# Ten feed-forward blocks of a routed decoder layer scheduled from early counts, nine from the final counts

### Which function is being tuned?

```
x = layernorm(x + self_attention(x))           # 16 heads, 4 key/value heads, rotary, causal
x = layernorm(x + cross_attention(x, ctx))     # 16 heads, strided mask
idx = argmax(x @ Wg + bg)                      # 4 experts
h   = gelu(x @ W1[idx] + b1[idx])              # 128 -> 512
y   = h @ W2[idx] + b2[idx]                    # 512 -> 128
x   = layernorm(x + y)
```

### What was edited?

From the counts after 52 tiles (6656 tokens) it works out, for each expert, how many whole blocks of 512 its region already holds. Over four experts these are at least (6656 - 4 x 511 + 511) // 512 = 10. The first ten entries of the block schedule come from a new table made of these counts; the other nine come from the final counts less the blocks already taken. VectorE makes the early table at the start of its step 64 and the final one after its part of block 0. SyncE loads the first rows when the scatters of 52 tiles are done, writes the padding ahead of block 3, and waits for all scatters and padding ahead of block 10.

```diff
+SURE_TILES = 52
+SURE_AT = 64
+SURE = (SURE_TILES * P - EXPERTS * (BLOCK - 1) + BLOCK - 1) // BLOCK
...
-            sp.wait_ge(lat_loaded, 80)
-            sp.wait_ge(S.ends_done, 1)
-            for e in range(EXPERTS):
-                end = sp.value_load(ends_i[0:1, e:e + 1], min_val=e * REGION, max_val=e * REGION + TOKENS)
-                sp.dma_start(xs[bass.ds(end, BLOCK), :].rearrange("(p k) c -> p (k c)", k=BK), padrows[:]).then_inc(padded, 16)
-            sp.wait_ge(S.expert_done, 1)
-            sp.wait_ge(S.sched_done, 1)
+            def load_pads():
+                sp.wait_ge(S.ends_done, 1)
+                for e in range(EXPERTS):
...
+            def entry(j, row, top):
+                table, n = (sure_i, j) if j < SURE else (sched_i, j - SURE)
+                if n == 0:
+                    sp.wait_ge(S.expert_done, 1 if j < SURE else 2)
+                    sp.wait_ge(S.sched_done, 1 if j < SURE else 2)
+                return sp.value_load(table[0:1, row, n:n + 1], min_val=0, max_val=top)
...
             def load(j, k, i):
-                if isinstance(j, int) and j == 0:
+                if j == 0:
+                    sp.wait_ge(lat_loaded, 80)
                     load_weights(0, 0)
+                    for n in range(8):
+                        sp.wait_ge(routed[n], 16 * len(range(n, SURE_TILES, 8)))
+                if j == 3:
+                    load_pads()
+                if j == SURE:
                     for n in range(8):
                         sp.wait_ge(routed[n], 16 * (TILES // 8))
                     sp.wait_ge(padded, 16 * (EXPERTS + SPARE))
...
+            def sure_schedule():
+                after(dve, S.base, SURE_TILES // 4 - 1)
+                end = base[(SURE_TILES // 4 - 1) % 2][0:1, :]
+                chain(tt(sure_i[:, 2, 0:EXPERTS], end, K.ebase[0:1, :], ALU.subtract))
+                chain(V.tensor_scalar(sure_i[:, 2, 0:EXPERTS], sure_i[:, 2, 0:EXPERTS], BLOCK.bit_length() - 1, None, ALU.arith_shift_right))
+                full = sure_f[:, 0, 0:EXPERTS]
+                chain(V.tensor_copy(full, sure_i[:, 2, 0:EXPERTS]))
+                cum, spread = running(sure_f, full, sure_i)
+                dve.wait_ge(S.expert_done, 1)
+                rows(sure_f, sure_i, spread, full, K.jrow[0:1, :])
+                V.memset(taken[:, EXPERTS:EXPERTS + 1], 0.0)
+                chain(V.tensor_scalar(low, cum, float(SURE), None, ALU.min))
+                V.tensor_copy(taken[:, 0:1], low[:, 0:1])
+                chain(tt(taken[:, 1:EXPERTS], low[:, 1:], low[:, 0:EXPERTS - 1], ALU.subtract))
+                chain(V.tensor_scalar(start_, t_[:, 0:1].broadcast_to([1, 32]), float(BLOCK), None, ALU.mult))
+                chain(tt(start_, start_, K.jrow[0:1, :], ALU.add))
...
             def step(t, k, i):
+                if t == SURE_AT:
+                    sure_schedule()
...
-            block_steps(dve, block_step, 2)
+            def block_step_and_schedule(j, k, i):
+                block_step(j, k, i)
+                if j == 0:
+                    schedule()
+
+            block_steps(dve, block_step_and_schedule, 2)
```

More of the change, by code:

```diff
@@ L228, in build @@
         padrows = sb("padrows", [P, BK * ROW])
-        sched_f = sb("sched_f", [1, 8, 32])
-        sched_i = sb("sched_i", [1, 3, 32], I32)
+        sched_f, sure_f = sb("sched_f", [1, 8, 32]), sb("sure_f", [1, 8, 32])
+        sched_i, sure_i = sb("sched_i", [1, 3, 32], I32), sb("sure_i", [1, 3, 32], I32)
+        taken = sb("taken", [1, 2 * EXPERTS + 33])
         ends_i = sb("ends_i", [1, EXPERTS], I32)
@@ L317, in _ @@
                 sp.dma_start(xs[DUMMY + n * BLOCK:DUMMY + (n + 1) * BLOCK, :].rearrange("(p k) c -> p (k c)", k=BK), padrows[:]).then_inc(padded, 16)
-            sp.wait_ge(lat_loaded, 80)
-            sp.wait_ge(S.ends_done, 1)
-            for e in range(EXPERTS):
-                end = sp.value_load(ends_i[0:1, e:e + 1], min_val=e * REGION, max_val=e * REGION + TOKENS)
-                sp.dma_start(xs[bass.ds(end, BLOCK), :].rearrange("(p k) c -> p (k c)", k=BK), padrows[:]).then_inc(padded, 16)
-            sp.wait_ge(S.expert_done, 1)
-            sp.wait_ge(S.sched_done, 1)
+            def load_pads():
+                sp.wait_ge(S.ends_done, 1)
+                for e in range(EXPERTS):
+                    end = sp.value_load(ends_i[0:1, e:e + 1], min_val=e * REGION, max_val=e * REGION + TOKENS)
+                    sp.dma_start(xs[bass.ds(end, BLOCK), :].rearrange("(p k) c -> p (k c)", k=BK), padrows[:]).then_inc(padded, 16)
+            def entry(j, row, top):
[4 more added lines that the diff above has]
+                return sp.value_load(table[0:1, row, n:n + 1], min_val=0, max_val=top)
             def load_weights(j, k):
                 if live(j, BLOCKS):
-                    expert = sp.value_load(sched_i[0:1, 0, bass.ds(j, 1)], min_val=0, max_val=EXPERTS - 1)
+                    expert = entry(j, 0, EXPERTS - 1)
                     after(sp, S.y_ps, j - 4)
@@ L337, in load_rows @@
                 if live(j, BLOCKS):
-                    row = sp.value_load(sched_i[0:1, 1, bass.ds(j, 1)], min_val=0, max_val=DUMMY + (SPARE - 1) * BLOCK)
+                    row = entry(j, 1, DUMMY + (SPARE - 1) * BLOCK)
                     after(sp, S.res_done, j - 4)
@@ L711, in _, with chain, running @@
             tt(bo_b[:], ps1[:, 0:E], bo_b[:], ALU.add).then_inc(S.bo_done, 1)
+            count = [0]
+            def chain(ins):
+                count[0] += 1
+                ins.then_inc(S.sched_v, 1)
+                dve.wait_ge(S.sched_v, count[0])
+            jb = K.jidx[0:1, :].unsqueeze(1).broadcast_to([1, EXPERTS, 32])
+            def running(f, src_, n):
+                upto = f[:, 1, 0:EXPERTS * EXPERTS].rearrange("p (a b) -> p a b", b=EXPERTS)
+                chain(tt(upto, src_.unsqueeze(1).broadcast_to([1, EXPERTS, EXPERTS]),
+                         K.upto[0:1, :].rearrange("p (a b) -> p a b", b=EXPERTS), ALU.mult))
+                cum = f[:, 1, EXPERTS * EXPERTS:EXPERTS * EXPERTS + EXPERTS]
+                chain(V.tensor_reduce(cum, upto, AX.X, ALU.add))
+                spread = f[:, 2:2 + EXPERTS, :]
+                chain(tt(spread, jb, cum.unsqueeze(2).broadcast_to([1, EXPERTS, 32]), ALU.is_ge))
+                chain(V.tensor_reduce(f[:, 7, :], spread[:, 0:EXPERTS - 1].rearrange("p e j -> p j e"), AX.X, ALU.add))
+                V.tensor_copy(n[:, 0, :], f[:, 7, :]).then_inc(S.expert_done, 1)
+                return cum, spread
@@ new lines, in rows @@
+            def rows(f, n, spread, width, start):
+                chain(V.tensor_scalar(width, width, -float(BLOCK), float(REGION), ALU.mult, ALU.add))
+                chain(tt(spread, spread, width.unsqueeze(2).broadcast_to([1, EXPERTS, 32]), ALU.mult))
+                chain(V.tensor_reduce(f[:, 6, :], spread.rearrange("p e j -> p j e"), AX.X, ALU.add))
+                tt(n[:, 1, :], f[:, 6, :], start, ALU.add).then_inc(S.sched_done, 1)
+            t_, tnext, start_ = taken[:, 0:EXPERTS], taken[:, 1:EXPERTS + 1], taken[:, EXPERTS + 1:EXPERTS + 33]
@@ new lines, in _ @@
+            low = taken[:, EXPERTS + 33:2 * EXPERTS + 33]
+            def sure_schedule():
[14 more added lines that the diff above has]
+                chain(tt(start_, start_, K.jrow[0:1, :], ALU.add))
@@ new lines, in schedule @@
+            def schedule():
+                after(dve, S.base, TILES // 4 - 1)
+                end = base[(TILES // 4 - 1) % 2][0:1, :]
+                V.tensor_copy(ends_i[:], end).then_inc(S.ends_done, 1)
+                chain(tt(sched_i[:, 2, 0:EXPERTS], end, K.esub[0:1, :], ALU.subtract))
+                chain(V.tensor_scalar(sched_i[:, 2, 0:EXPERTS], sched_i[:, 2, 0:EXPERTS], BLOCK.bit_length() - 1, None, ALU.arith_shift_right))
+                need, left = sched_f[:, 0, 0:EXPERTS], sched_f[:, 0, EXPERTS:2 * EXPERTS]
+                chain(V.tensor_copy(need, sched_i[:, 2, 0:EXPERTS]))
+                chain(tt(left, need, t_, ALU.subtract))
+                _, spread = running(sched_f, left, sched_i)
+                chain(tt(need, need, tnext, ALU.subtract))
+                dve.wait_ge(S.expert_done, 2)
+                rows(sched_f, sched_i, spread, need, start_)
@@ L890, in _ @@
             steps(dve, step)
[L893 to L923, removed]
             def block_step(j, k, i):
```

### What does the profiler show before the change?

The page is one execution under the profiler, slowest core; times in us unless marked ns, Lnnn a source line. Parts: engine busy times, 40 slices in busy tenths (PEclk is TensorE's granted clock), DMA queues, the critical chain, the costliest instruction groups (busy, mean ns, idle before and its releaser), DMA issues. The chain is left out here.

```text
span 704.4 us, 19290 instructions
## 1 busy us (share of the span) xinstructions
PE 630.4 (89%) x6050; PEld 509.9 (72%) x6050; DVE 550.5 (78%) x2562; ACT 511.1 (73%) x1935; POOL 456.6 (65%) x761
## 2 busy tenths in 40 slices
PE   3789999999999999999999999998735999999960
PEld 2357888888888888888888888887623777777650
DVE  1368999999999999999999999998631556656640
ACT  1579999999999999999999999996302343343320
POOL 2335657777777777778777787875550366666673
PEclk9999999999999999999999999999756999999995
DMA  5101101111111111111111111101026354554210
GB/s 144 40 17 30 36 24 42 35 35 44 32 47 33 42 37 38 42 32 46 33 48 33 33 46 33 39 17 63 13 86 203 111 166 138 145 157 139 77 38 11
DMA packets 44837, 42.72 MB, mean 61 GB/s; under 512 B 8046, under 2 KB 36629, under 8 KB 44738
## 3 DMA queue, kind: packets, MB, share of 16 engines
q1 hardware_dynamic: 40256, 32.97, 16.9%
q0 software_dynamic: 4480, 8.53, 3.7%
q10 hardware_dynamic: 2, 0.00, 0.0%
HBM read 31.06 MB, written 11.20 MB: 60 GB/s over the span
## 5 line engine op out<-in xcount | busy, mean ns | idle before, releaser
L676 ACT ACTIVATE gl<-ps,wr 128x512 f32<-128x512 f32 x76 | 52.1, 687 | 85.1 <-PE ps L538 83.5
L1019 POOL DMA_INDIRECT routed_rows<-x,ipos x64 | 67.6, 1056 | 56.4 <-POOL x L1016 53.1
L1024 POOL TENSOR_TENSOR kx<-qTk,cst 128x512 f32<-128x512 f32 x64 | 66.7, 1042 | 48.1 <-ACT qTk L659 44.7
L1042 POOL DMA_INDIRECT out<-on,ids x76 | 75.1, 989 | 23.3 <-issue 22.7
L538 PE MATMUL ps<-xrT,wr 128*128 128x512 f32 x152 | 70.7, 609 | 0.9 <-DVE xrT L950 0.9
L544 PE MATMUL ps<-wr,gl 128*128 128x128 f32 x608 | 71.3, 275 | 0.1
L544 PEld LDWEIGHTS ps<-wr,gl 128*128 128x128 f32 x608 | 69.5, 192 | 0.8 <-issue 0.5
L646 ACT ACTIVATE pr<-ps,nmx 128x64 f32<-128x64 f32 x256 | 62.8, 372 | 0.0
L636 ACT ACTIVATE pr<-ps,nmx 128x64 f32<-128x64 f32 x256 | 60.1, 330 | 2.2 <-DVE nmx L810 2.2
L1049 POOL TENSOR_TENSOR rstd<-ve,cst 128x4 f32<-128x4 f32 x19 | 19.8, 1040 | 47.6 <-DVE ids L946 27.7
L538 PEld LDWEIGHTS ps<-xrT,wr 128*128 128x128 f32 x152 | 28.3, 196 | 29.9 <-issue 29.9
(11 more groups left out here) (180 smaller groups left out, 2277.1 us busy)
## 6 DMA issues: line engine op xcount, KB each, us to landing
wr<-wpack SPq DMA_DIRECT2D x19, 514.5 KB, 3.5
xr<-routed_rows SPq DMA_DIRECT2D x19, 264.0 KB, 2.9
xT<-xT_in SPq DMA_DIRECT2D x64, 64.0 KB, 2.3
x_in<-x SPq DMA_DIRECT2D x64, 64.0 KB, 2.1
cT<-cT_in SPq DMA_DIRECT2D x64, 64.0 KB, 1.9
routed_rows<-padrows SPq DMA_DIRECT2D x7, 264.0 KB, 2.5
b2b<-b_rows SPq DMA_DIRECT2D x19, 64.0 KB, 3.5
out<-on,ids POOLq DMA_INDIRECT x76, 2.3
```

The source lines that it names most:

```text
L676: nc.scalar.activation(gl[(k - 1) % 2][:, fc, :], hid[fc][:], ACT.Gelu, bias=wr[(k - 1) % 4][:, FF + FC * E + fc:FF + FC * E + fc + 1]).th ...
L1019: Q.indirect_dma_start(xs, bass.IndirectOffsetOnAxis(ipos[s // 4 % 2][:, (s % 4):(s % 4) + 1], 0), x2[s % 8][:], None, bounds_check=DUMMY ...
L1024: tt(kx[s % 2][:].rearrange("p (b g k) -> p b g k", b=2, g=G), qTk[s % 2][:, P:2 * P].rearrange("p (b k) -> p b k", b=2).unsqueeze(2).broa ...
L1042: Q.indirect_dma_start(out, bass.IndirectOffsetOnAxis(ids[kb % 4][:, q:q + 1], 0), on[kb % 4][:, q, :], None, bounds_check=TOKENS - 1, oob ...
```

### What were the times without the change?

| what | before |
|---|---|
| median of three runs | 705.82 us |
| the profiled execution, its own time | 706.2 us |
| its span in the trace | 704.4 us |
| TensorE / VectorE / ScalarE / GpSimd busy, share of the span | 89% / 78% / 73% / 65% |
| mean granted TensorE clock | 0.958 |
| TensorE busy from 520 to 530 us | 0.29 us |
| TensorE busy from 530 to 540 us | 3.42 us |
| TensorE busy from 550 to 660 us | 110 of 110 us |
| last indirect store's issue | 694.92 us |

### What was predicted before the run?

Before block 0 the kernel waits for rows; near step 64 VectorE is the bound, 4.87 of 5 us busy. The sum was 705.8 - 14.4 + 3.2 = 694.6 us, range 691.3 to 698.3.

### What happened to the run time?

The edit saved 1.4% of the run time.

The changed kernel takes 695.73 us (four runs, 695.33 to 696.99) against 706.04 us (705.53 to 706.57) for the kernel before on that occasion: the ratio is 0.9857, 95% interval 0.984 to 0.9874, so it is faster by 10.3 us. On a second occasion it took 696.51 us (four runs, 695.82 to 697.89) against 705.50 (seven runs, 704.80 to 706.88), ratio 0.9876 (0.9855 to 0.9896). Forecast were 694.6 us, 691.3 to 698.3.

A forecast was written before the change was run, and what follows sets the result against it.

The forecast's parts named there:

- What the change gains: Before block 0: the wait for schedule, padding, scatters and load goes, so transposes start 14.4 us sooner.
- That the final schedule hides: Behind VectorE's first copy: the final schedule's 2.8 us fit into its 6.53 us idle before block 1's copy.
- What the change costs: At VectorE's step 64, near 470 us: a second schedule of about 4 us, counted as 3.2 us net.
- The slack it counted on: In the draining steps, 3.37 of 5 us busy: slack can give about 1 us of the stop back.
- the way to slower: Near 470 us VectorE's stop starves TensorE, clock 0.50, about 30 busy us stretch by half: 710.4 us; slower 0.02.
- The slow first matmuls: At block 0: the clock is at 0.50 before the gap already, so the same slow first matmuls were expected.

### Why was the prediction nearly right, with its price too small?

**What the change gains.** The prediction said that block 0's transposes no longer wait for the schedule, padding, last scatters and load, and would start 14.4 us sooner, right behind the last counts. That held. From the start of the last ranking matmuls to the first transposes it took 0.99 us and not 15.18, so these come 14.2 us sooner. This is the main cause of the outcome: with early loads of ten fixed blocks and no early table the kernel took 690.19 us against 705.37, and with the early table but no early load it took 711.21.

**That the final schedule hides.** It was to fit into VectorE's idle time before block 1's copy. It was taken at 2.8 us and took 3.56 (527.31 to 530.87 us), and VectorE idled 2.32 us more; from block 1's transposes to the end the traces agree within 0.1 us.

**What the change costs.** The prediction took about 4 us for the early chain on VectorE, of which about 1 us would come back in the draining steps, the last steps of the attention stage, and set 3.2 us in all. The chain takes 3.9 us, but the price was 5.5 to 5.8 us: the kernel with the table and without the early loads took 5.8 us more than the one before, and the changed kernel took 5.5 us more than the one with fixed blocks and no table. This is the step that failed, and it failed in two ways.
- The slack it counted on was not there. A busy share of 3.4 of 5 us late in the attention stage was read as room for the stop. From the second step behind the stop (step 65) to the last ranking matmuls the two kernels without the table took 43.55 and 42.66 us, and the five executions with the table at step 64 took 42.89 to 44.04 us: nothing came back that stands out of this spread. VectorE's idle time in the drain is time in which it waits for others, 10.7 us for TensorE and 1.9 us for GpSimd from 477 to 520 us in the kernel before, while TensorE waits 6.5 us and GpSimd 8.7 us for it. With the table moved from step 64 to step 69, where VectorE is less busy, TensorE still stood idle 3.01 us behind the 3.8 us chain, and the stretch up to the ranking matmuls was 3.1 us longer than without a table.
- The clock was left out of the sum and was told only as the way to slower. TensorE idled 3.27 us, its granted clock fell from 1.00 to 0.50, and the next step took 8.95 us (7.63 in another execution) and not 6.61. With eight matmuls that only keep TensorE busy during the stop it took 6.45 us. So the step is long by the clock, but how much of the kernel's time this is stays unresolved: the filled kernel was 1.0 and 1.3 us faster than the changed one, within the spread of the runs. The whole rest of the stage at half clock, 15 us more, which the way to slower supposed, did not come: the clock was 1.00 again from 480 us, and fell for good only near 506.

The Trainium skill, page "TensorE: Matmul & The Clock Gate", Part 1, says that the throttled clock is the default and that activity lifts it, so that idleness brings 1.2 GHz back. These traces agree: the granted clock fell from 1.00 to 0.50 as TensorE idled for 3.27 us and stayed at 1.00 where the eight matmuls filled it.

**The slow first matmuls.** The prediction expected the same slow first matmuls in block 0. They were as slow, at a granted clock of 0.50 and 1.09 us for four transposes in both kernels. But the clock was back at 1.00 about 5 us behind the first transpose and not 6.5, and block 0 took 6.97 us up to the next transposes, not 7.71. Over the other executions this stretch was between 6.90 and 7.77 us whatever the kernel, so the difference is put down to chance.

**The sum.** Forecast were -14.4 + 3.2 = -11.2 us. The parts measured -15.2 and +5.8 us, -9.3 together, and the whole change -10.3 and -9.0 us on two occasions. The gain without the table exceeds the 14.2 us of the gap by about 1 us, which its trace has where the clock changes (0.90 us in the drain, 0.31 us in block 0). So the forecast came as near as it did partly by luck: it had the price 2.3 to 2.6 us too small, and the gain 0.8 us too small as well.

### What carries over to other kernels?

When a later stage waits for something that the last of the earlier work decides, look for the part of the decision that is already certain; here ten of nineteen blocks were, and that was enough to hide padding, scatters and loads of the rest. Price a serial chain that is put in the middle of a pipeline at its full length, also where its engine shows idle time, unless that idle time is shown to be nobody's wait. Then look at what TensorE does meanwhile: 3.27 us without work cost it here most of a step at half its clock, and eight matmuls of no use in a bank it already owned kept the clock up, which was worth about 1 us at the end, not resolved from the spread of the runs.

### What did the runs show of the hardware?

- The granted clock fell from 1.00 to 0.50 in the last microsecond of 3.27 us of TensorE idling. It was back at 1.00 about 7 us later in one execution and about 3.5 us later in another, and so the same kernel lost 2.34 us in one execution and 1.02 us in another for the same stop (step 64 of 8.95 and 7.63 us against 6.61). At half clock the start-to-start of two 256-column bfloat16 matmuls was 0.21 to 0.22 us (0.18 to 0.19 for the first pair behind the idling), at full clock 0.10 to 0.13. The Trainium skill, "TensorE: Matmul & The Clock Gate", Part 1, gives the start-to-start as N over 1.2 GHz while the array is cold, an estimate of 0.213 us for 256 columns; all pairs but the first agree.
- In the drain the clock fell near 498 us in the kernel before and between about 497 and 507 us in the others (windows of 2 us), and in some it rose once more before it fell for good. The stretch from step 63 to the ranking differed by 0.9 us between two executions whose work in it was equal (57.38 and 56.48 us), with the fall near 498 and near 502 us, and the start of step 63 differed by up to 1.4 us for a reason that stays open. Differences below about 1 us in this kernel can't be put down to an edit from one trace.
- The chain's eighteen small VectorE instructions, on 1 to 128 elements of one partition and nearly all waiting for the one before, took 3.9 us, 0.22 us each. None is long (0.06 to 0.35 us); their number makes the price.
